# Expert blocks in two phases with unrolled code, and another order of the FFN products between two layers

**Profile.** The page is one execution under the profiler, slowest core; times in us unless marked ns, Lnnn a source line. Parts: engine busy times, 40 slices in busy tenths (PEclk is TensorE's granted clock), DMA queues, the critical chain, the costliest instruction groups (busy, mean ns, idle before and its releaser), DMA issues.

```text
span 368.8 us, 6646 instructions
## 1 busy us (share of the span) xinstructions
PE 289.8 (79%) x1682; PEld 187.9 (51%) x1683; DVE 199.2 (54%) x678; ACT 185.4 (50%) x442; POOL 134.6 (36%) x179
## 2 busy tenths in 40 slices
PE   8878789969776786888989886389289999999920
PEld 3344345433443333533545444334089989899910
DVE  7686535865536368454565674374034555455405
ACT  7114567657675150185777853200037667676720
POOL 5663340133124305031010477357305454455440
PEclk9999999999999699599999999559769999999975
DMA  7421202119500210020200011003112222222127
GB/s 252 145 86 52 89 4 89 36 33 370 215 3 0 89 57 28 10 85 7 92 1 4 11 56 50 16 32 121 54 52 64 76 70 63 68 68 68 45 72 298
DMA packets 17848, 27.95 MB, mean 76 GB/s; under 512 B 3810, under 2 KB 11019, under 8 KB 17547
## 3 DMA queue, kind: packets, MB, share of 16 engines
q1 hardware_dynamic: 14906, 21.82, 17.3%
q0 software_dynamic: 2352, 5.14, 4.0%
q10 hardware_dynamic: 560, 0.65, 0.6%
HBM read 13.77 MB, written 7.21 MB: 57 GB/s over the span
## 4 chain that ended last, share of the span: by engine, by line
PE 54%; DVE 13%; POOL 11%; issue 8%; ACT 6%; DMA 4%; SPq 1%; DVEq 0%; ACTq 0%; POOLq 0%
PE mring L1214 10%; PE sc L1222 10%; POOL sorted_rows L605 8%; PE nd L1166 6%; PE sc L1153 5%; DVE maxima L895 5%; PE mring L1142 5%; PE ring L1131 3%; PE ring L1261 2%; DVE xn L855 2%; PE sc L1240 2%; ACT probs L707 2%; PE ring L1175 2%; DMA probs<-results 2%; PE ring L1207 2%
## 5 line engine op out<-in xcount | busy, mean ns | idle before, releaser
L707 ACT ACTIVATE probs<-sc 77x512 f32<-77x512 f32 x128 | 68.4, 589 | 38.1 <-PE sc L1153 37.9
L895 DVE TENSOR_REDUCE maxima<-mring 128x4 f32<-128x308 f32 x128 | 56.3, 474 | 39.4 <-PE mring L1142 36.2
L809 ACT ACTIVATE probs<-mring,e_b 128x128 f32<-128x128 f32 x160 | 45.7, 369 | 55.4 <-PE mring L1214 55.4
L693 POOL DMA_INDIRECT results<-probs,goes_to x40 | 40.0, 1000 | 53.2 <-ACT probs L799 52.6
L1142 PE MATMUL mring<-ka,qs 128*128 128x308 f32 x128 | 42.1, 378 | 13.4 <-DVE maxima L895 11.2
L1153 PE MATMUL sc<-qs,ka 128*77 128x512 f32 x128 | 48.4, 453 | 3.4 <-ACT probs L707 3.4
L611 POOL TENSOR_SCALAR ln_var<-ln_mv 128x4 f32<-128x4 f32 x16 | 3.9, 244 | 128.2 <-DVE ln_mv L846 128.0
L1214 PE MATMUL mring<-xs,hid 128*128 128x128 f32 x320 | 44.5, 284 | 0.5 <-DVE hid L1071 0.5
L1222 PE MATMUL sc<-w,probs 128*128 x320 | 44.3, 281 | 0.7 <-ACT probs L809 0.7
L1142 PEld LDWEIGHTS mring<-ka,qs 128*128 128x128 f32 x128 | 24.7, 197 | 36.2 <-DVE maxima L895 24.0
L1214 PEld LDWEIGHTS mring<-xs,hid 128*128 128x128 f32 x320 | 40.5, 199 | 1.4 <-DVE hid L1071 0.8
(11 more groups left out here) (141 smaller groups left out, 389.4 us busy)
## 6 DMA issues: line engine op xcount, KB each, us to landing
qs<-qh SPq DMA_DIRECT2D x16, 256.0 KB, 2.4
w<-in_w SPq DMA_DIRECT2D x2, 2048.0 KB
hid<-sorted_rows SPq DMA_DIRECT2D x40, 72.0 KB, 1.8
qs<-ql SPq DMA_DIRECT2D x8, 256.0 KB, 2.3
probs<-results SPq DMA_DIRECT2D x4, 512.0 KB, 4.8
x<-in_x SPq DMA_DIRECT2D x4, 256.0 KB, 4.2
out<-x SPq DMA_DIRECT2D x4, 256.0 KB, 2.4
results<-probs,goes_to POOLq DMA_INDIRECT x40, 2.3
```

What stands on the lines that cost most here:

```text
L693: pool.indirect_dma_start(out=results, out_offset=bass.IndirectOffsetOnAxis(ap=goes_to[:, u:u + 1], axis=0), in_=ys[:, u], in_offset=None) ...
L707: nc.scalar.activation(probs[0:CTX, g % PROB_SLOTS], sc[0:CTX, g % SC_BANKS], ACT.Exp).then_inc(exp_done, 1)
L809: ins = nc.scalar.activation(ht[:, u % 2, i], mring[:, u % 2, 128 * i:128 * i + 128], ACT.Relu, bias=e_b1[:, bass.ds(e[u] * FF_BLOCKS + i, ...
L895: drains(nc.vector.tensor_reduce(maxima[:, r % 2, t, c::GROUPS], src, AX.X, ALU.max), "a", r, i)
```

**Starting point.**

| | us |
|---|---|
| median of 3 runs | 375.79 (373.19 to 376.76) |
| the profiled execution | 371.07 |
| its span, first to last instruction | 368.8 |
| TensorE busy | 289.8 |
| VectorE, ScalarE, GpSimd busy | 199.2, 185.4, 134.6 |
| mean granted clock of TensorE | 0.921 |

**Task.**

```
logits = x_flat @ gate_w.T
probs = jax.nn.softmax(logits / TEMPERATURE, axis=-1)
topk_probs, topk_idx = jax.lax.top_k(probs, TOPK)          # TOPK = 2
hidden = jax.nn.relu(jnp.einsum('th,ehf->tef', x_flat, w1) + b1[None])   # f = 512
all_out = jnp.einsum('tef,efh->teh', hidden, w2) + b2[None]
gathered = jnp.take_along_axis(all_out, topk_idx[:, :, None], axis=1)
y_flat = jnp.sum(gathered * topk_probs[:, :, None], axis=1)
```

**Change tried.**

**Phases.** Slots, offsets, pads and the table exist once per phase; phase 0 is samples 0 and 1, phase 1 samples 2 and 3. A phase has 16 full blocks and seven more for the experts' remainders: 23, so 46 in all. Blocks are items of `LATE`, written out, with no loop on any engine, and the routing of samples 2 and 3 and the table of phase 1, cut into parts, stand between them. The last 14 warming products are gone.

**Weights ahead.** `w1_own` has three slots, and DVE copies the weights of block n+1 in block n. `xs` and the transposition use other PSUM banks.

**Biases outside the loop.** The second biases are added to x per sample: the probabilities of the two chosen experts (`share`) are transposed (`shares`), copied, multiplied with the 8 x 128 biases (`biases`) and added to x by DVE. The bias addition in each block is gone.

**Weighing ahead.** ACT weighs block n-2 straight from PSUM and before the activations of block n.

**GpSimd** sends results in between the scatters of samples 2 and 3. **SP** issues all pads, and loads the results of samples 0 and 1 after the load of block 34.

**Between the layers** the FFN's output products and the layer-1 norms have another order, and in rounds 2 and 5 the output product stands later.

```diff
-           ("fq", 1), ("apply", 8), ("tr", 4), ("xt", 4), ("q", 4), ("qh", 4), ("fo", 1), ("apply", 7), ("ql", 4), ("ftr", 3),
-           ("stats", 9), ("fp", 3), ("fq", 2), ("hidden", 3), ("apply", 9), ("fo", 2), ("tr", 5), ("xt", 5), ("q", 5), ("qh", 5),
-           *tiles_of(4, range(4)), ("stats", 10), ("fq", 3), *tiles_of(4, range(4, 8)), ("fo", 3), ("exp table",),
-           *tiles_of(4, range(8, 12)), ("ql", 5), *tiles_of(4, range(12, 16)), ("apply", 10), ("mt", 4), ("mx", 4),
-           ("tr", 6), ("xt", 6), ("v", 1, 3), *tiles_of(5, range(6))]
+           ("fp", 2), ("hidden", 1), ("fq", 0), ("o", 3), ("resid", 3), ("fo", 0), ("stats", 8), ("hidden", 2), ("fq", 1),
+           ("stats", 7), ("apply", 8), ("fo", 1), ("fq", 2), ("tr", 4), ("xt", 4), ("q", 4), ("qh", 4), ("apply", 7), ("ql", 4),
+           ("fo", 2), ("ftr", 3), ("stats", 9), ("fp", 3), ("hidden", 3), ("exp table",), *tiles_of(4, range(4)), ("apply", 9),
+           *tiles_of(4, range(4, 8)), ("tr", 5), ("xt", 5), ("fq", 3), ("q", 5), ("qh", 5), *tiles_of(4, range(8, 12)), ("ql", 5),
+           ("fo", 3), *tiles_of(4, range(12, 16)), ("mt", 4), ("mx", 4), ("stats", 10), ("v", 1, 3), *tiles_of(5, range(2)),
+           ("apply", 10), ("tr", 6), ("xt", 6), *tiles_of(5, range(2, 6))]
...
-    return (4, 5, 5) if r % BATCH >= BATCH - 2 or r > BATCH else (5, 6, 7)
+    return (4, 5, 5) if r % BATCH == BATCH - 1 or r == ROUNDS - 2 else (5, 6, 6) if r == BATCH + 1 else (5, 6, 7)
...
+PHASES, PADS_AT, RESULTS_AT = 2, 17, 35
...
+LATE = [("values", LAST, 3), ("evac", LAST, 1), *routed(B2, *TILE_STAGES),
+        ("nt", LAST, 1), ("norm", LAST, 1), ("table", 0, 1), ("bt", LAST), ("ot", LAST), *routed(B2, "transpose"),
+        ("table", 0, 2), *routed(B2, "logits"), ("o", LAST), *routed(B2, "exp"), ("table", 0, 3), ("table", 0, 4),
+        ("resid", LAST), *routed(B3, "stats"), *routed(B2, "choose"), ("shares", 0), ("shares", 1), ("biases", 0),
+        ("biases", 1), *routed(B3, *TILE_STAGES), ("warm", 2), ("first rows",),
+        *blocks(0), *routed(B2, "count"), *blocks(1), *routed(B3, "transpose"), *routed(B2, "place 0"), *blocks(2),
+        *routed(B2, "place 1"), *routed(B3, "logits"), *blocks(3), *routed(B3, "exp"), *blocks(4), *routed(B3, "choose 0"),
+        *blocks(5), *routed(B3, "choose 1"), *blocks(6), *routed(B3, "choose 2"), *blocks(7), *routed(B3, "choose 3"),
+        *blocks(8), *routed(B3, "count"), *blocks(9), *routed(B3, "place 0"), *blocks(10), *routed(B3, "place 1"),
+        *blocks(11), ("table", 1, 0), *blocks(12), ("table", 1, 1), *blocks(13), ("table", 1, 2), *blocks(14), ("table", 1, 3),
+        *blocks(15), ("table", 1, 4), *blocks(*range(16, 39)),
+        ("combine", 0), *blocks(39, 40, 41), ("combine", 1), *blocks(*range(42, 46)), ("last blocks",),
+        ("shares", 2), ("shares", 3), ("biases", 2), ("biases", 3), ("combine", 2), ("combine", 3)]
...
-REGION = TOKENS + 128
+PHASE_USED = TOPK * TOKENS // PHASES // 128 + EXPERTS - 1
+USED = PHASES * PHASE_USED
+REGION = TOKENS // PHASES + 128
...
-BLOCKS = TOKENS * TOPK // 128 + EXPERTS
-SPARE = BLOCKS - TOKENS * TOPK // 128
+PHASE_BLOCKS = TOKENS * TOPK // PHASES // 128 + EXPERTS
+BLOCKS = PHASES * PHASE_BLOCKS
+SPARE = EXPERTS
+PHASE_ROWS = EXPERTS * REGION + SPARE * 128
+PHASE_TILES = TOKEN_TILES // PHASES
...
+W_SLOTS = 3
...
+            def load_block(n):
+                u, phase, at = n % UNROLL, n // PHASE_USED, table_at(n)
+                if n % PHASE_USED == 0:
+                    sp.wait_ge(pads_sent[phase], 16 * (EXPERTS + 1))
+                    for b in (2 * phase, 2 * phase + 1):
+                        sp.wait_ge(rows_sent[b], 16 * TILES * TOPK)
+                    sp.wait_ge(table_done, phase + 1)
+                first = sp.value_load(blk_row[0:1, at:at + 1], min_val=0, max_val=PHASES * PHASE_ROWS - 128)
+                wait(sp, ys_weighed, n - UNROLL + 1)
+                wait(sp, goes_known, n - UNROLL + 1)
+                sp.dma_start(rows[:, u], sorted_rows[bass.ds(first, 128), :]).then_inc(rows_in[u], 16)
+
...
+            pad_experts(sp, 0, range(EXPERTS))
+            for n in range(PADS_AT):
+                load_block(n)
+            for e in range(EXPERTS):
+                pad_experts(sp, 1, (e,))
+                if PADS_AT + e < PHASE_USED:
+                    load_block(PADS_AT + e)
+            for n in range(PHASE_USED, RESULTS_AT):
+                load_block(n)
+            for u in range(UNROLL):
+                sp.wait_ge(ys_sent[u], 16 * len(range(u, PHASE_USED, UNROLL)))
+            load_results(0)
+            load_results(1)
+            for n in range(RESULTS_AT, USED):
+                load_block(n)
+            store(0)
+            store(1)
+            for u in range(UNROLL):
+                sp.wait_ge(ys_sent[u], 16 * len(range(u, USED, UNROLL)))
+            load_results(2)
+            load_results(3)
...
+            norm(3 * BATCH)
+            norm(3 * BATCH + 1)
+            scatter_rows(0)
+            norm(3 * BATCH + 2)
+            scatter_rows(1)
+            norm(3 * BATCH + 3)
+            scatter_rows(2, 0, 1)
+            send_results(0)
+            scatter_rows(2, 2)
+            send_results(1)
+            scatter_rows(2, 3)
+            for n in range(2, 6):
+                send_results(n)
+            for t in range(TILES):
+                scatter_rows(3, t)
+                send_results(6 + 2 * t)
+                send_results(7 + 2 * t)
...
             def weigh(n, u, e):
-                act.wait_ge(ys_done, n + 1)
-                nc.scalar.activation(ys[:, u], ys[:, u], ACT.Identity,
+                act.wait_ge(y_ready, n + 1)
+                wait(act, ys_sent[u], 16 * (n // UNROLL))
+                nc.scalar.activation(ys[:, u], sc[:, u % 2, 0:DIM], ACT.Identity,
                                      scale=rows[:, u, bass.ds(e + WEIGHT, 1)]).then_inc(ys_weighed, 1)
...
+            def hidden_block(n):
+                u = n % UNROLL
+                experts_at(act, n)
+                e = expert_of(act, n, n)
+                if n >= 2:
+                    weigh(n - 2, (u - 2) % UNROLL, expert_of(act, n, n - 2))
+                act.wait_ge(zt_ready, n + 1)
+                wait(act, y_ready, n - 1)
+                for i in range(FF_BLOCKS):
+                    ins = nc.scalar.activation(ht[:, u % 2, i], mring[:, u % 2, 128 * i:128 * i + 128], ACT.Relu,
+                                               bias=e_b1[:, bass.ds(e * FF_BLOCKS + i, 1)])
+                ins.then_inc(ht_done, 1)
...
+                elif kind == "biases":
+                    b, = which
+                    wait_full(dve, "biases", b)
+                    drains(nc.vector.tensor_tensor(x[:, b].rearrange("p t d -> p (t d)"), bank("biases", b),
+                                                   x[:, b].rearrange("p t d -> p (t d)"), ALU.add), "biases", b)
...
+            def own_weights(n):
+
+                experts_at(dve, n)
+                wait(dve, zt_ready, n - W_SLOTS + 1)
+                e = expert_of(dve, n, n)
+                nc.vector.tensor_copy(w1_own[:, n % W_SLOTS], w1[:, bass.ds(e * FF, FF)]).then_inc(w1_copied, 1)
+
+            def block_at(n):
+                u = n % UNROLL
+                if n == 0:
+                    own_weights(0)
+                if n + 1 < USED:
+                    take_up(n + 1, (u + 1) % UNROLL)
+                    own_weights(n + 1)
+                e = expert_of(dve, min(n + 1, USED - 1), n)
+                wait(dve, ys_sent[u], 16 * (n // UNROLL))
+                nc.vector.tensor_copy(goes_to[:, u:u + 1], rows[:, u, bass.ds(e + GOES, 1)]).then_inc(goes_known, 1)
+
...
+            def block_at(n):
+                u = n % UNROLL
+                if n + 1 < USED:
+                    turn_rows(n + 1, (u + 1) % UNROLL, (n + 1) // UNROLL)
+                first_product(n, u)
+                experts_at(pe, n)
+                if n:
+                    second_product(n - 1, (u - 1) % UNROLL, expert_of(pe, n, n - 1))
 
...
+                    pe.wait_ge(exp_done, HEADS * ROUNDS)
+                    pe.wait_ge(nd_copied, 2 * ROUNDS)
+                    turn_rows(0, 0, 0)
+                elif kind == "shares":
+                    b, = which
+                    pe.wait_ge(shared, b + 1)
+                    wait_bank(pe, "shares", b)
+                    for t in range(TILES):
+                        ins = nc.tensor.transpose(bank("shares", b)[0:EXPERTS, 128 * t:128 * t + 128], share[:, TILES * b + t],
+                                                  ident[:])
+                    fills(ins, "shares", b)
+                elif kind == "biases":
+                    b, = which
+                    wait_drained(pe, "shares", b)
+                    wait_bank(pe, "biases", b)
+                    for t in range(TILES):
+                        ins = nc.tensor.matmul(bank("biases", b)[:, 128 * t:128 * t + 128],
```

(1 more changed line is left out.)

340 lines of the change are left out of this document (161 added, 179 removed).

**Forecast.** It took work order between layers, GpSimd's late scatters before the experts and TensorE in the blocks as bounds; terms summed to -24.7 us, span 344.1, scaled by the runs' median to 351 us, range 343 to 361.

**Effect.** The edit saved 6.6% of the run time.

| | us |
|---|---|
| changed kernel, median of 4 runs | 349.66 (348.09 to 356.33) |
| kernel before, median of 4 runs | 374.49 (371.54 to 376.76) |
| ratio | 0.9339, 95% interval 0.9254 to 0.9424 |

Unedited and measured again beside the experiments, the changed kernel had medians of 351.12 (4 runs; ratio 0.9409, 0.9348 to 0.947) and 351.42 us (7 runs; 0.9377, 0.9313 to 0.9441).

The account below looks back on a forecast made before the run.

Parts of the forecast that it names:

- one of the signs that I had named for being wrong: Expert blocks: the forecast is wrong if the blocks of phase 0 last over 2.2 us on average.
- Between the layers, -6.0: First FFN result to first layer-1 scores: the new order brings the scores from 152.12 to 146, -6.0 us.
- The first block, -30.5: Start of the experts: first product at 238.5 instead of 268.96, before the later shift, -30.5 us.
- The blocks: Expert blocks: six more +11.7, no loops -1.5, routing +3.0, VectorE +1.0, GpSimd +1.0 us.
- the end of the loops: Turns of eight blocks: 3.5 us of losses go, five loads of packed experts cost 2.0, together -1.5 us.
- Routing and VectorE's squeeze in blocks 0 to 16: Early blocks: routing on TensorE +3.0 us, VectorE's pieces of routing and table +1.0 us.
- The pause at block 22, +1.0: Ahead of block 22's product: TensorE waits for block 23's rows behind GpSimd's scatters and sends, +1.0 us (bounds 0 and 4).
- The end, -3.4 with the weighing: After the blocks: weighing no longer follows an addition, -0.5; only two loads and four additions after the last send, -2.9 us.
- The sum of -24.7: Whole kernel: all terms together take the span from 368.8 to 344.1 us.
- GpSimd as the bound of phase 0: Phase 0 blocks: GpSimd's issues wait for weight copies, block 23's rows come 6 us later, 357 us; 12%.
- VectorE as the bound of blocks 1 to 16: Blocks 1 to 16: handover costs not hidden, a block lasts 2.4 instead of 1.95 us, 357 us; 13%.
- No gain between the layers: Between the layers: the new order brings nothing, 357 instead of 350.8 us; 12%.

Follow-up runs that it names:

- e1: The changed kernel run again with no edit, for a profile of an execution near the median: 351.12 us, ratio 0.9409.
- e10: The changed kernel with two slots instead of three for the copied first weights, the kernel of e8 run again: 352.89 us, ratio 0.942.
- e4: The changed kernel with biases of samples 0 and 1 moved behind block 21 and no warming ahead of the first rows: 348.99 us, ratio 0.9333.
- e3: The changed kernel with GpSimd's bias additions and key copies moved ahead of the last normalisation between the layers: 350.84 us, ratio 0.9376.
- e11: The changed kernel with the edits of e3, e4 and e5, plus warming products where TensorE stood still: 347.89 us, ratio 0.9312.
- e2: The changed kernel with the order between the layers of the kernel before: 359.1 us, ratio 0.9597.
- e5: The changed kernel with sample 2 counted and placed ahead of the first rows and another order of GpSimd's scatters and sends: 353.0 us, ratio 0.9403.
- e7: The changed kernel with the experts' second biases left out of the computation: 350.91 us, ratio 0.9355.
- e8: The changed kernel with two slots instead of three for the copied first weights: 359.08 us, ratio 0.9601.
- e12: The changed kernel with ScalarE weighing block n-2 behind the activations of block n instead of ahead: 353.51 us, ratio 0.941.

**Why the prediction came out, and where it was wrong.**

The forecast was 351 and its range held the result, but not every term did, and one of the signs that I had named for being wrong came up (point 3). The terms, against e1 and, where the clock matters, e10, whose clock fell least (0.953) and whose two slots changed nothing:

1. **Between the layers, -6.0: too large.** Mask 3 to mask 5 fell from 86.01 to 82.34 (-3.7) and 81.39 (-4.6); with the next stage and the rounds ahead it left -2.0 (e1) and -4.3 (e10) at the slots of sample 1. Up to the row of maxima the walk was right: where the rounds ahead ran at a clock of 1.00 as before (e4, e10), it left SP at 141.34 and 141.29, and I had 141.5. In e1 it was 143.67, of which 1.2 us lie ahead of mask 3. The step that failed is the next one, walked "by hand with the durations of today", from that row to the first scores. In e10:

```profile
141.29 0.58 SPq L555 DMA_DIRECT2D qs<-mx  x1
...
142.58 3.38 DVE L952 TENSOR_SCALAR xn<-x,ln_mv,ln_rstd 128x128 f32<-128x128 f32 x4
...
148.76 1.06 PE L1259 MATMUL sc<-qs,ka 128*77 128x512 f32 x2
```

I had 4.5 us from the row to the scores (4.42 in the kernel before), and it took 7.47 here and 7.42 in e1, so the scores came at 148.76 and 151.09, not at 146. The new order brought two additions of GpSimd and the last normalisation of VectorE together, and that lasted 3.37 instead of the 1.10 I had carried over. e3 moved the additions, got the normalisation back and left 5.37. e11, with the same edit, took 80.01 from mask 3 to mask 5, the whole -6.0. But the next stage gave 1.5 of it back in all three runs with that edit (57.41 to 57.44, clock 0.97, against 55.89 in e1, e4 and e10, clock 1.00). From mask 3 to the slots of sample 1 e10 took 137.28 and e11 137.45, so of this gain nothing is seen at the experts. Runs without the edit had the 57.4 too (e2, e5, e7, e8); whether the edit brings it is not shown.
2. **The first block, -30.5: right in size.** From the slots of sample 1 to the first product I had 238.5 - 220.88 = 17.6, and it took 17.63 and 17.54. The product came at 236.55 and not at 232.5 because most of the 6.0 of point 1 was not there. I named VectorE's row as the last. Its two bias additions ended at 234.15, TensorE's warming, for which I had no term, at 234.63, and the rows were there near 234.5. So it was close, but without the biases (e7) only 0.18 came back, and SP's eight pads, which I held to be covered, were last.
3. **The blocks: right in sum, by luck.** Expected +15.2 (11.7 - 1.5 + 3.0 + 1.0 + 1.0), measured 95.73 - 80.39 = +15.3, with errors that cancel. Steady blocks took 1.95. Before, 80.39 - 39 x 1.95 = 4.3 us were lost in 39 steps, 1.1 of them because the first two products ran low (2.07 and 1.92 us) and 3.2 at the turns of the loop and two small places. After it 0.9 were lost outside of the start and of block 22. So the end of the loops gave about 2.3 where I had 1.5, and the start, for which I had no term, 1.1. Routing and VectorE's squeeze in blocks 0 to 16 cost 32.95 - 16 x 1.95 = 1.75 instead of 4.0. The wait for the rows of block 23, ahead of block 22's product, and the low clock behind it cost 5.3 instead of 1.0. With it the blocks of phase 0 lasted (289.28 - 236.55) / 23 = 2.29 us on average, over the 2.2 that I had named as a sign of being wrong; without those 5.3 it is 2.06.
4. **The pause at block 22, +1.0: far too small.** The last scatter was issued at 278.42; my 281.6, less the 6 us of shift, is 275.6. Of the 2.8 between them 1.8 are the late start of the row of 28 issues (243.15), and 1.0 its length, 35.3 us for 27 steps where I had 34.3. The landing took 4.19, where I had carried 2.30 over, and 1.27 more passed until the load. Why it took 4.19 is open. That sends and pads run beside it is not enough: the scatters issued from 270 to 278 us had both beside them and landed in 2.3 to 2.5. Of the eight profiles in which it ended the wait it took 3.54 to 4.41 in seven, and 2.36 in e7. TensorE asked at 282.04, 1.8 later than in my counting. Then came what I had no term for: after 3.71 us of standing still the next products ran low. So it was in every profile with a wait of 3.04 to 4.06 us there, and in none with 0.43 to 1.80 (e5, e7, e12). e5 and e11 bear it out: with sample 2 placed earlier and fewer sends ahead of the last scatter the wait falls to 1.44 or, with the bias products in its place, to none, and the low clock behind it is gone.
5. **The end, -3.4 with the weighing: 16.52 against 19.45, so -2.9.**
6. **From the sum to the forecast.** The sum gave a span of 344.1; e1 had 348.8 and e10 346.5. The forecast stood nearer to the result than this, because I scaled by 375.79 / 371.07 = 1.3%, the profiled execution of before being a quick one. The medians differ by 24.8 us in the first measurement and by 22.7 and 22.8 in the later ones; the quickest executions beside each other by 23.5 (371.54 and 348.09) and 21.9 (371.13 and 349.24). The sum of -24.7 was about 2 too large, and that 351 lies within 1.4 us of all three medians is in part luck.

**The rivals.** GpSimd as the bound of phase 0 did not come in its form: its issues took 984 ns with scatters and sends mixed, 8 more than the earlier trace rows, so the price per issue that I took by the row was right, though the pause that this rival speaks of did come, by the late start and the landing of point 4. By the Trainium skill, page "SBUF — State Buffer", section "SBUF: two separate sides", a copy of VectorE would keep the descriptors waiting; here, beside 39 copies of 432 ns, the issues got no longer than by those 8 ns, and the median landing was 2.4 us for sends and 2.3 for scatters (2.3 for both before). VectorE as the bound of blocks 1 to 16 fell: TensorE was busy for 32.90 of 32.95 us, and VectorE, which I had counted as full there, gaps included, for 21.27. No gain between the layers fell with e2.

One wait I had overlooked: VectorE's copy of the target rows in block n waits for the send of block n-8. It had VectorE wait 9.3 us in the blocks of e1, and once TensorE for 0.37 (block 20); in e4 it cost block 18 most of its 3.35 us step.
